# Reordering one step of an attention loop: scores of two heads ahead of the small matmuls, probs by values at the end

### Which function is being tuned?

```python
def attn(z):                       # z: (8, 512, 128)
    zn = layernorm(z) * ln_w + ln_b
    q, k, v = split_heads(zn @ W_qkv + b_qkv)      # 16 heads of 8
    attn = softmax(q @ k.T / sqrt(8))
    return z + merge_heads(attn @ v) @ W_proj + b_proj
def ffn(x):
    pb = softmax(x @ gate_w + gate_b)
    top = argmax(pb)                               # one expert for each token
    y = pb[top] * (gelu(x @ w1[top] + b1[top]) @ w2[top] + b2[top])
    return x + y
x = layernorm(z + attn(z))
out = layernorm(x + ffn(x))
```

### What does the change do?

On TensorE, a step's order was: first maximum, small matmuls (`before_pv`), second maximum, scores of two heads, third maximum, probs by values, projection and the like (`after_pv`), fourth maximum, scores of the other two heads. It becomes: two maxima, scores of two heads, small matmuls, two maxima, scores of two heads, probs by values, projection. On ScalarE the copy of a unit's finished outputs (`copy_pv`) moves from the end of step kc = 0 to the beginning of step kc = 1, ahead of the copy of the maxima rows. On VectorE the row sums and the normalisation of a token tile come after the second maximum of a step in place of the third.

```diff
@@ VectorE, between()
-                if (g, kc) in TOKENS_AT and i == 2:
+                if (g, kc) in TOKENS_AT and i == 1:
@@ ScalarE, slots()
                     for kc in range(QB):
+                        if kc == 1 and not (first and g == 0):
+                            copy_pv(s - 1, (g - 1) % NG, None if first else b)
                         if kc == 1 and not (last and g == NG - 1):
                             act.wait_ge(mrow_in[g], MROWS * (b + 1))
                             copy_mrow(s + 1)
...
-                        if kc == 0 and not (first and g == 0):
-                            copy_pv(s - 1, (g - 1) % NG, None if first else b)
@@ TensorE, slots()
                     for kc in range(QB):
                         ahead(s + 2, 4 * kc)
-                        before_pv(b, g, kc, first, last, later)
                         ahead(s + 2, 4 * kc + 1)
                         scores(s, kc, 0)
+                        before_pv(b, g, kc, first, last, later)
                         ahead(s + 2, 4 * kc + 2)
+                        ahead(s + 2, 4 * kc + 3)
+                        scores(s, kc, 1)
                         if kc > 0:
                             pv(s, g, kc - 1)
                         elif not (first and g == 0):
                             pv(s - 1, (g - 1) % NG, QB - 1)
                         after_pv(b, g, kc, first, last, later)
-                        ahead(s + 2, 4 * kc + 3)
-                        scores(s, kc, 1)
```

### What does the profiler show before the change?

The page is one execution under the profiler, slowest core; times in us unless marked ns, Lnnn a source line. Parts: engine busy times, 40 slices in busy tenths (PEclk is TensorE's granted clock), DMA queues, the critical chain, the costliest instruction groups (busy, mean ns, idle before and its releaser), DMA issues.

```text
span 697.1 us, 11886 instructions
## 1 busy us (share of the span) xinstructions
PE 517.4 (74%) x3769; PEld 217.2 (31%) x3770; DVE 452.1 (65%) x1068; ACT 407.6 (58%) x918; POOL 263.6 (38%) x534
## 2 busy tenths in 40 slices
PE   3449988777778787878787878787786871799970
PEld 1202222222222222222222222222222131799970
DVE  7688887666766676668656765777686025377760
ACT  2307786566656665666566656765665650488860
POOL 6302222332633362346034603420340305057774
PEclk9858999999999999999999999999999996799995
DMA  5552149210511061106111611151110001122210
GB/s 141 154 180 87 42 165 280 74 43 14 179 53 35 22 188 36 32 32 182 32 32 32 182 32 32 54 161 32 31 47 2 2 1 58 47 54 60 59 45 13
DMA packets 48657, 51.35 MB, mean 74 GB/s; under 512 B 8174, under 2 KB 36305, under 8 KB 48604
## 3 DMA queue, kind: packets, MB, share of 16 engines
q1 hardware_dynamic: 45756, 46.19, 22.7%
q0 software_dynamic: 2272, 4.24, 1.8%
q10 hardware_dynamic: 576, 0.27, 0.1%
HBM read 28.64 MB, written 22.00 MB: 73 GB/s over the span
## 4 chain that ended last, share of the span: by engine, by line
PE 44%; ACT 18%; DVE 12%; issue 9%; POOL 8%; DMA 5%; SPq 2%; POOLq 0%; DVEq 0%; ACTq 0%
ACT probs L1052 12%; PE ps L1268 10%; PE ps L1230 9%; DVE negm L736 7%; PE ps L1248 6%; PE ps L1258 3%; DMA out<-oT,out_number 2%; ACT oT L1059 2%; PE ps L1300 2%; PE ps L1283 2%; PE ps L1342 2%; PE ps L1486 2%; POOL routed L575 2%; PE ps L1295 1%; PE ps L1495 1%
## 5 line engine op out<-in xcount | busy, mean ns | idle before, releaser
L736 DVE TENSOR_REDUCE negm<-ps 128x1 f32<-128x512 f32 x480 | 309.0, 685 | 146.4 <-PE ps L1230 144.0
L1052 ACT ACTIVATE probs<-ps 128x512 f32<-128x512 f32 x512 | 277.8, 595 | 195.2 <-PE ps L1258 194.5
L1230 PE MATMUL ps<-ks,qs 64*128 64x512 bf16 x512 | 188.8, 399 | 17.3 <-DMA ks<-k_rows 9.6
L1248 PE MATMUL ps<-qs,ks 64*128 64x512 bf16 x512 | 158.3, 386 | 9.5 <-ACT probs L1052 9.5
L1258 PE MATMUL ps<-q_low,k_low 64*128 64x512 bf16 x512 | 150.0, 381 | 0.0
L1268 PE MATMUL ps<-probs,vs 128*32 128x512 f32 x1024 | 137.8, 611 | 2.8 <-ACT oT L1059 1.7
L1230 PEld LDWEIGHTS ps<-ks,qs 64*128 64x128 bf16 x512 | 46.6, 95 | 102.5 <-DVE negm L736 60.4
L536 POOL CAST negm_p<-negm 128x16 bf16<-128x16 f32 x32 | 6.2, 195 | 180.2 <-DVE negm L736 159.9
L1162 ACT ACTIVATE rest<-ps,probs 128x128 f32<-128x128 f32 x156 | 44.8, 380 | 13.5 <-PE ps L1486 13.3
L1258 PEld LDWEIGHTS ps<-q_low,k_low 64*128 64x128 bf16 x512 | 44.6, 95 | 24.7 <-issue 0.7
L1486 PE MATMUL ps<-rest,probs 128*128 128x128 f32 x312 | 43.2, 283 | 0.6 <-ACT rest L1155 0.6
(11 more groups left out here) (176 smaller groups left out, 611.3 us busy)
## 6 DMA issues: line engine op xcount, KB each, us to landing
qs<-q_rows SPq DMA_DIRECT2D x64, 128.0 KB
ks<-k_rows SPq DMA_DIRECT2D x64, 128.0 KB
q_rows<-parts SPq DMA_DIRECT2D x14, 384.0 KB, 3.2
k_rows<-parts SPq DMA_DIRECT2D x14, 384.0 KB, 5.0
probs<-routed SPq DMA_DIRECT2D x39, 65.0 KB, 1.8
x_sb<-z SPq DMA_DIRECT2D x8, 256.0 KB, 5.5
w_sb<-w SPq DMA_DIRECT2D x1, 2048.0 KB, 9.7
q_rows<-parts SPq DMA_DIRECT2D x7, 256.0 KB, 3.9
```

The lines of the kernel that those rows point to most:

```text
L736: V.tensor_reduce(negm[:, v % 2, i % 2, i // (2 * QB), i // 2 % QB:i // 2 % QB + 1], ps[:, max_bank(v, i), :], AX.X, ALU.max, negate=True) ...
L1052: A.activation(probs[:, GRP * (kc % 2) + j, :], ps[:, exp_bank(s, i), :], ACT.Exp, scale=SCALE)\
L1230: T.matmul(ps[:, bank, :], qs[r, g, j, P * qb:P * (qb + 1)], ks[r, g, j, :], start=True, stop=True).then_inc(sm["max_ok"], 1)
L1248: T.matmul(ps[:, exp_bank(s, i), :], ks[r, g, j, keys], qs[r, g, j, :], start=True, stop=False)
```

### What were the times without the change?

| | |
|---|---|
| median of 3 runs | 703.18 us (699.54 to 703.56) |
| the profiled execution's time | 699.05 us |
| its span in the profile | 697.1 us |
| TensorE (PE) busy | 517.4 us, 74% |
| VectorE (DVE) busy | 452.1 us, 65% |
| ScalarE (ACT) busy | 407.6 us, 58% |
| GpSimd (POOL) busy | 263.6 us, 38% |
| chain that ended last | PE 44%, ACT 18%, DVE 12%, issue 9%, POOL 8%, DMA 5% |
| mean granted TensorE clock | 0.945 of full speed |

### What did the forecast say?

TensorE was taken to set the pace during attention, losing time to waiting small matmuls. Savings of 35 us (maxima rows) and 10 us (residual), less 9 us for bank waits, gave 36 us: 703 to 667 us, 8 in 10 between 648 and 692.

### Faster or slower?

The edit saved 11.2% of the run time.

The changed kernel takes 622.13 us (621.75 to 625.31) against 701.68 us for the kernel before, measured beside it: a ratio of 0.8876, with a 95% interval of 0.884 to 0.8913. That is 79.6 us less. I had forecast 667 us, with a range down to 648.

What follows compares the result with a forecast made beforehand.

Steps and rivals of the forecast that it cites:

- The main cause: During attention TensorE sets the pace, losing time to small matmuls ahead of the scores that wait for another engine.
- What shortened the waits: Two maxima and two heads' scores, 0.75 us, go before the waits; ScalarE's mrow copy no longer follows the last two exponentials.
- The wait for the maxima rows: Steps kc = 1, ScalarE's mrow copy: 43.1 us in 27 waits, 0.3 us of each left, saving 35 us.
- The wait for the residual: Projection's small matmuls, VectorE's y_sb: 17.3 us in 14 waits, 0.5 us of each left, saving 10 us.
- the four largest rows of TensorE's waits: Waits during attention: mrow copy 22.5 + 11.1 + 9.5 us, residual 17.3 us; 45 us of savings claimed.
- The price: Fourth maximum waits for VectorE to reduce the first: 3.1 us a step against 2.56, 0.3 us for 30 steps, 9 us.

### Why was the prediction right in its direction and far off in its size?

**The main cause, right.** TensorE stood in front of small matmuls that waited for another engine to empty the bank they share, and these waits are what went. Between the beginning of the second sequence and the end of attention TensorE's busy time is the same, 361.6 us, and its idle time fell from 104.2 to 29.3 us; this stretch became 74.8 us shorter, and the profiled spans differ by 74.7. In a kernel whose TensorE order was left alone, and where ScalarE copied the maxima rows two exponentials earlier, the wait for them vanished from the trace and the time fell from 704.11 to 671.68 us. This shows that these waits were time, and not idle time that something else would have filled.

**What shortened the waits: half right.** The forecast gave two reasons. One was that the change puts 0.75 us of TensorE's work, two maxima and two heads' scores, in front of each wait. That is wrong: the same amount stood there before. Between the matmul whose result is copied and the small matmul that waits for the bank there were a maximum, two heads' scores and a maximum before, and there are two maxima and two heads' scores after: six matmuls and some 0.8 us in both. The other reason is right, and it is the whole of it for the maxima rows: their transposition now stands behind both pairs of scores of its step, so ScalarE no longer has two exponentials to make ahead of the copy. The copy begins 0.31 us after the transposition in place of 2.27, and in the kernel where nothing but this copy was moved ahead of the two exponentials, 32 us came back. On VectorE the same happens, which the forecast did not see: the projection now stands behind the fourth maximum, so one maximum is reduced between projection and residual in place of two, and the residual begins 0.60 us sooner.

**The wait for the maxima rows: term too small.** I had put down 0.3 us as left of each of the 27 waits, and 35 us saved. The trace after has one such wait, of 0.2 us, and none of the others: 42.9 us saved, 8 more. A copy that begins 2.0 us sooner more than covers a wait of 1.6. I also wrote as if the change moved that copy. ScalarE's program is the same in both kernels; it is TensorE's order that makes ScalarE's copy come in time.

**The wait for the residual: right in size, by luck.** 10 us forecast, 17.3 - 8.9 = 8.4 us measured; 0.64 us are left of a usual wait of 1.24. I had taken 0.75 us of TensorE's work off the wait; what came off it were the 0.60 us by which VectorE is sooner.

**What the sum left out: the step that failed.** I counted the four largest rows of TensorE's waits (ScalarE's copy of the maxima rows in front of three kinds of transposes, and VectorE's residual), 60.4 us, and put the others at nothing, though they are of the same kind and stand in the same list. From 104 us to nearly the end of attention the list adds up to 96.7 us before and 26.8 us after, 69.9 us less. The four rows carry 42.9 + 8.4 = 51.3 of that. The others carry the rest: the ranks' wait for the chosen experts 8.4 to 3.2 us, the layer norm's transposes 5.7 to 2.7, the values' matmul 5.2 to 2.2, the scores' wait for ScalarE's bank 5.6 to 2.2, the gate's wait (2.8 us) off the list, and the waits and issue gaps in front of the maxima transposition 7.9 to 2.2. These are 23.1 us, against 4.5 us of waits that came new or grew (2.7 us for a bank of maxima, 1.8 us for two DMAs).

**The price: term too large.** I had put down 9 us for maxima that wait for a bank in 30 steps. In the changed kernel that wait is 3.1 us in 15. A bare step takes 3.04 us (58.22 to 61.26 in the trace), close to the 3.1 forecast, but I compared it with 2.56 us of pure TensorE work. Before, the same step took 59.96 - 57.12 = 2.84 us, since the second score waited 0.26 us for ScalarE there. So a bare step loses 0.2 us, and from the first transposition of maxima rows to the one of the second sequence, mostly such steps, it is 63.65 us after and 63.05 before.

With the terms as measured the sum for this stretch is 42.9 + 8.4 + 23.1 - 4.5 = 69.9 us, where the forecast had 36: of the missing 34, 23 are waits that it did not count, 8 the maxima rows and 4.5 a price that was half of the forecast's, less 1.6 for the residual. The stretch itself is 74.8 us shorter; the other 5 us are waits in the last steps and gaps that the list of waits does not name. Of the 79.6 us between the medians, 4.9 are not in the profiled spans at all.

**Why both halves are needed, which the prediction did not see.** With the small matmuls moved alone the kernel took 677.62 us, with probs by values moved alone 701.26 us: 27 and 3 us less than before, where both together give 79.6. Each half took away most of the 43.1 us of waits for the maxima rows (13.8 and 11.2 us were left), by different means. Moving probs by values alone makes the copies come sooner (that of the maxima rows 0.63 us after their transposition), but leaves only one matmul between the transposition or projection and the small matmul that waits, in place of six, so that 15.0 us of the residual's 17.3 stayed. Moving the small matmuls alone leaves the copies late (2.27 us) and puts eleven matmuls there. Both together have the early copies and six. But each half alone also put both long pieces of a step, the small matmuls and probs by values, on one side of the two pairs of scores. Then the scores wait for a bank that ScalarE still reads, 33.4 us in 122 waits and 27.4 us in 98, where before had 9.5 and after has 2.9 us; and TensorE shows 28 and 36 us more busy time for the same 3769 matmuls. In the orders of before and after one long piece stands between each pair of scores and the next. A control in the changed kernel shows what such an order costs when the waits for the maxima rows and the residual are out of the way: with the small matmuls behind both pairs of scores there was none of them, and it took 652.45 us, 30 more. But there most of the new waits were for VectorE to empty a bank of maxima (51), fewer for ScalarE (15), so it shows the cost and not that ScalarE's bank is its only cause.

**What was ruled out.** That ScalarE was starved because probs by values stood between the pairs of scores: moving it alone gave 3 us. That VectorE's earlier normalisation mattered: with it put back the changed kernel took 623.86 us. That TensorE's matmuls got cheaper by a better pairing: a step with transposes to tokens takes 3.09 us both before (313.00 to 316.09) and after, and spoiling the pairing in the changed kernel (the small matmuls behind the third maximum) cost 5 to 7 us. How the busy time that the halves added divides between lone matmuls and restarts after a wait is not separated by any run. Nor was it tried to move VectorE's residual ahead of the maxima in the kernel before, which by the traces would shorten its wait without any change to TensorE.

### What carries over to other kernels?

When an in-order engine stands in front of an instruction that waits for another engine, look first at what that other engine has to do between the result and its copy: here the order of TensorE decided how many exponentials and maxima stood ahead of the copy, and that is what shortened the waits. More ready work in front of the wait helps only if it is more than stood there before; count it in both orders. When you price the move, add up the whole list of that engine's waits and not its longest rows. Look also at what the move leaves on the other side: with few banks between producer and consumer, long pieces that need none of these banks did best here between the bursts that fill them, one in each gap. Two moves that each give little can give much together, so a change of order is tried whole before its halves are judged.

### What did the runs show of the hardware?

Two matmuls on different halves of the rows (64 of the 128) run nearly at the same time. Each is shown with 0.39 us, but in the changed kernel pairs follow each other by 0.22 us: 289.08, 289.31 and 289.52 for maxima, scores and their low parts, while one that stands alone ahead of other work takes 0.32 us, 308.93 to 309.25 in the kernel with the small matmuls moved alone. The Trainium skill says of small-K matmuls, in "TensorE: Matmul & The Clock Gate", part 3, that tiles in distinct row groups run concurrently; this trace agrees, with two matmuls in each 0.22 us.

The busy time of TensorE is no measure of its work. The same 3769 matmuls show 517.4, 520.5, 536.0, 545.7, 553.4 and 554.8 us in six orders. In these traces a pair adds 0.22 us and one that stands alone 0.32 us. The Trainium skill's first page, "Trainium Kernel Development and Optimization", section Performance Expectations, calls matmul busy time a bad metric for the distance to the roofline, because matmuls are pipelined; these six numbers agree. Nor is idle time the whole of a wait: in the kernel with the small matmuls moved alone, two scores with 0.26 us of idle time between them start at 307.17 and 307.81, 0.64 us apart, where two scores without a wait are shown with 0.60 us in all, 0.38 us of it the second's own, and so start 0.22 us apart. The wait cost 0.42 us.

The granted clock was a small part of it at most: it was 1.00 from 104 to 490 us after and 0.99 from 104 to 560 us before, where it was down twice, to 0.72 from 366 to 372 us and to 0.81 from 541 to 550. The first made its sequence 1.2 us longer than the ones beside it.
